# Loading each tile of x by two transfers of 64 rows in place of one of 128

### Which function is being tuned?

```python
h = gelu(gelu(cond @ W0 + b0) @ W1 + b1)
att = softmax(h @ W2 + b2)                                  # (128, 8)
agg_w = einsum('bk,koi->boi', att, weight[..., 0])
agg_b = att @ bias_k
flat = (einsum('boi,bih->boh', agg_w, x) + agg_b[:, :, None]).reshape(8192, 1024)
scores = softmax(flat @ router_weight.T + router_bias)
topk_w, topk_idx = top_k(scores, 8)
w_sum = topk_w.sum(axis=-1, keepdims=True)
w_dense = zeros((8192, 64)).at[arange(8192)[:, None], topk_idx].add(topk_w)
out = x + (flat * w_sum + w_dense @ expert_bias).reshape(x.shape)
```

### Which lines change?

A load of a tile becomes two transfers, rows 0 to 63 and then rows 64 to 127, issued one after the other on SyncE's queue. Both raise the slot's semaphore by 16, and the two waiting places wait for 32 for each tile in place of 16.

```diff
+LOAD_ROWS = [slice(0, C), slice(C, P)]
+LANDED = 16 * len(LOAD_ROWS)
...
             def load_x(j):
-                sp.dma_start(x_sb[:, j % SLOTS, :], x_tiles[j]).then_inc(x_loaded[j % SLOTS], 16)
+                for rows in LOAD_ROWS:
+                    sp.dma_start(x_sb[rows, j % SLOTS, :], x_tiles[j][rows, :]).then_inc(x_loaded[j % SLOTS], 16)
...
                     for k in (j, j + 1):
-                        dve.wait_ge(x_loaded[k % SLOTS], 16 * (k // SLOTS + 1))
+                        dve.wait_ge(x_loaded[k % SLOTS], LANDED * (k // SLOTS + 1))
...
             def turn_first(j):
-                pe.wait_ge(x_loaded[j], 16)
+                pe.wait_ge(x_loaded[j], LANDED)
```

### What does the profiler show before the change?

How to read it: one execution, slowest core, us unless ns; L and a number is a source line. 1 busy time by engine, 2 the same in 40 slices (tenths; PEclk the granted TensorE clock), 3 DMA queues, 4 the chain that set the end, 5 groups by cost and what they waited for, 6 DMA issues and landing times.

```text
span 231.6 us, 8045 instructions
## 1 busy us (share of the span) xinstructions
PE 219.3 (95%) x3514; PEld 122.5 (53%) x3514; DVE 147.5 (64%) x440; ACT 119.9 (52%) x132; POOL 34.3 (15%) x33
## 2 busy tenths in 40 slices
PE   3999999998999999999899999999999989999991
PEld 2897775453765545545544644554554725434330
DVE  2432889995699897589619892689639830770002
ACT  3537675345426523753357433734373427767662
POOL 2502203002402300140002400240012202000000
PEclk9999999999999999999999999999999999999997
DMA  6999999995970998699779999899974404485877
GB/s 166 378 413 323 345 406 404 413 360 204 366 245 3 358 367 319 237 364 376 299 267 328 368 383 334 294 353 369 349 294 184 178 8 183 185 339 207 345 287 277
DMA packets 19811, 68.76 MB, mean 297 GB/s; under 512 B 2430, under 2 KB 2944, under 8 KB 19776
## 3 DMA queue, kind: packets, MB, share of 16 engines
q1 hardware_dynamic: 19480, 68.17, 79.1%
q10 hardware_dynamic: 296, 0.07, 0.1%
HBM read 34.68 MB, written 33.55 MB: 295 GB/s over the span
## 4 chain that ended last, share of the span: by engine, by line
PE 84%; DVE 8%; ACT 2%; issue 2%; DMA 1%; ACTq 1%; DVEq 0%
PE out_ps L666 36%; PE p_ps L560 19%; PE p_ps L666 5%; PE p_ps L606 4%; DVE xT_sb L414 4%; PE p_ps L614 3%; PE p_ps L577 3%; PE p_ps L571 2%; PE p_ps L588 2%; PE out_ps L668 2%; DMA scores<-in_L_cond_b_dram 1%; PE out_ps L672 1%; ACT out_sb L304 1%; PE p_ps L594 1%; DVE out_sb L541 1%
## 5 line engine op out<-in xcount | busy, mean ns | idle before, releaser
L672 PE MATMUL out_ps<-x_sb,aT_own 64*64 64x512 f32 x228 | 106.2, 595 | 0.7 <-issue 0.7
L666 PE MATMUL out_ps<-x_sb,aT_own 64*64 64x512 f32 x228 | 105.9, 594 | 0.7 <-ACT out_sb L304 0.6
L304 ACT ACTIVATE out_sb<-out_ps,out_bias,w_sum 128x1024 f32<-128x1024 f32 (+1 forms) x57 | 65.8, 1194 | 47.4 <-PE out_ps L672 47.3
L668 PE MATMUL out_ps<-experts_sb,sT_sb 64*64 64x512 f32 x192 | 89.4, 598 | 0.0
L670 PE MATMUL out_ps<-experts_sb,sT_sb 64*64 64x512 f32 x192 | 89.4, 598 | 0.0
L414 DVE STREAM_TRANSPOSE xT_sb<-x_sb 128x1024 f32<-128x1024 f32 x56 | 64.8, 1214 | 23.5 <-DMA x_sb<-in_x_dram 23.5
L666 PEld LDWEIGHTS out_ps<-x_sb,aT_own 64*64 64x64 f32 x228 | 27.6, 133 | 54.8 <-issue 41.3
L560 PE MATMUL p_ps<-xT_sb,rT 32*64 32x256 f32 x1792 | 52.7, 377 | 1.8 <-issue 1.3
L560 PEld LDWEIGHTS p_ps<-xT_sb,rT 32*64 32x64 f32 x1792 | 40.2, 131 | 18.4 <-issue 12.6
L672 PEld LDWEIGHTS out_ps<-x_sb,aT_own 64*64 64x64 f32 x228 | 27.7, 132 | 2.1 <-issue 2.1
L251 POOL TENSOR_TENSOR z_halves<-z_halves 128x512 f32<-128x512 f32 x7 | 8.9, 1275 | 109.3 <-ACT z_halves L285 109.3
(11 more groups left out here) (111 smaller groups left out, 285.1 us busy)
## 6 DMA issues: line engine op xcount, KB each, us to landing
x_sb<-in_x_dram SPq DMA_DIRECT2D x64, 512.0 KB, 6.8
out_dram<-out_sb SPq DMA_DIRECT2D x62, 512.0 KB, 3.8
out_dram<-out_sb SPq DMA_DIRECT2D x4, 256.0 KB, 2.8
experts_sb<-n_L_ffn_expert_bias_dram SPq DMA_DIRECT2D x2, 256.0 KB, 13.6
out_sb<-L_ffn_router_weight_dram SPq DMA_DIRECT2D x1, 256.0 KB, 3.8
out_sb<-in_L_cond_weight_dram SPq DMA_DIRECT2D x4, 32.0 KB
out_sb<-in_cond_dram SPq DMA_DIRECT2D x1, 64.0 KB, 2.0
out_sb<-in_L_cond_W_dram SPq DMA_DIRECT2D x1, 64.0 KB
```

The lines of the kernel that those rows point to most:

```text
L304: nc.scalar.activation(out_sb[:, j % OT, cols], out_bank(j)[:, cols], ACT.Identity, bias=out_bias[:, j % KEEP:j % KEEP + 1], scale=w_sum[: ...
L666: nc.tensor.matmul(into[low, to_a], aT_own[low, own, :], x_sb[low, s, to_a], start=first, stop=last)
L668: nc.tensor.matmul(into[low, to_b], sT[high, own_high, low], experts_sb[high, to_b], start=first, stop=last)
L672: done = nc.tensor.matmul(into[high, to_b], aT_own[high, own, :], x_sb[high, s, to_b], start=first, stop=last)
```

### How long did it take before?

| what | value |
|---|---|
| median of 3 runs | 231.53 us (231.52 to 232.81) |
| the profiled execution's own time | 233.49 us |
| its span | 231.6 us |
| granted TensorE clock, mean of the core | 0.995 of full speed |
| TensorE busy | 219.3 us (95%) |
| VectorE busy | 147.5 us (64%) |
| ScalarE busy | 119.9 us (52%) |
| loads of x | 64 of 512 KB, median 6.8 us from issue to landing |
| stores of the output | 62 of 512 KB and 4 of 256 KB, medians 3.8 and 2.8 us |

### What was expected?

The prediction took TensorE to bound the kernel and added about half of 0.4 us or less at the last group and a few tenths elsewhere: 231.5 + 0.4 = 231.9 us, between 231.0 and 234.4.

### Faster or slower?

The edit cost 9.9% of the run time.

The changed kernel took 254.35 us (median of six runs, 253.18 to 256.42) against 231.53 us before: a ratio of 1.099, 95% interval 1.093 to 1.106. It is slower by 22.8 us, and the time lies far outside the range of the forecast.

A forecast was written before the change was run, and what follows sets the result against it.

The forecast's parts named there:

- TensorE bounds the kernel and its work is unchanged: Whole kernel: TensorE, busy 219.3 of 231.6 us, sets the time; the change leaves its work, bytes and row length alone.
- An added issue costs 0.5 to 1 us of SyncE, little of it on the path: SyncE's queue: 64 added issues take 32 to 64 us in all, mostly hidden as SyncE waits for finished output tiles.
- Arrival goes by bytes in a busy queue, so it hardly changes: Start, tiles two and later: issued about 1 us later, but DMA engines nine tenths busy, so bytes set arrival.
- At the start TensorE has earlier tiles to turn: Start of the kernel: TensorE still has earlier tiles to work on while later ones are issued about 1 us later.
- The tightest place is the last group, with 0.6 us of room: Last group, VectorE's scores to TensorE's next stage: a half issued 1 us later idles TensorE 0.4 us, probably half or less.
- a loop closing in every group: Later five groups, output-load-VectorE-TensorE loop: 0.6 us lost in each, 3 us, 234.5 us; slower by over 1% given 0.20.

### Why was the prediction wrong?

The forecast was 231.9 us, within 1% of before; the kernel took 254.35. The main cause: a transfer into 64 neighbouring partitions is written at little more than half the rate of one into all 128. With the DMA engines as busy as before, the core moved 236 GB/s from 12 to 20 us in place of 411. The neighbouring partitions are what matters, not the number of transfers, their issue or the rows that are read. With two transfers of 64 rows that take every second row and partition, the kernel took 232.05 us (231.54 before) and moved 409 GB/s from 30 to 34 us (407 before). With the very rows of the change read, but put into every second partition, it took 232.75 us in a single run. With as many and as large transfers as before, but into 64 neighbouring partitions, it took 266.35 us.

The Trainium skill, page "SBUF — State Buffer", section "Door 1: The DMA port swizzle (why `[64,N]` ≈ `[32,N]`)", says that partitions 0 to 63 reach only 8 of the 16 ports on the DMA side, and 64 to 127 the other 8, at 27.2 GB/s a port. By that rule 8 ports carry 218 GB/s, an estimate. The traces agree in size: 221 GB/s from 12 to 20 us where each transfer took one half of two tiles, and 236 with the halves of one tile in turn, 8% above the estimate. The same page's section "Can I just issue two DMAs to hit both halves?" answers no, with 6% gained in its own measurement. The trace agrees: lower and upper halves one behind the other in one queue moved 236 GB/s, 7% over the 221, and not the 411 of whole tiles.

Point by point:

- **TensorE bounds the kernel and its work is unchanged.** Right as to work (3514 matmuls in both), but TensorE's idle time went from 231.6 - 219.3 = 12.3 to 254.5 - 226.0 = 28.5 us. It did not stay the bound: of the chain of work that ended last TensorE had 84% before and 46% after. Its busy time grew by 6.7 us as well. One place shows how: after a wait of 5.36 us for VectorE, which waited for x, the granted clock averaged 0.71 from 46.9 to 52.0 us, between its levels of 1.2 and 2.4 GHz, and 128 matmuls took 5.12 us where they had taken 3.71.
- **An added issue costs 0.5 to 1 us of SyncE, little of it on the path.** Right as to the price: the median issue took 0.60 us. The rows given for it compare two issues in a free queue (0.58 us each) with two in a full one (about 1 us each); the first two whole tiles, in a free queue, took 1.11 us, so 0.56 each, and the claim holds. As to the path it holds only where the writes are fast. With even and odd rows all 64 added issues are there, the first store goes out 3.8 us after its tile was ready, and the kernel is no slower than before, within 0.4%. In the changed kernel the first store goes out as much after its tile, but then it lands 22.02 us later, and the chain that ended last runs through SyncE's issues up to 45.83 us.
- **Arrival goes by bytes in a busy queue, so it hardly changes.** This is the step that failed. It took the rate of the transfers as given and looked only at their number, their row length and their issue. A DMA share of nine tenths was read as a sign that the bytes set the pace at an unchanged rate; in truth the engines were just as busy at 236 GB/s as at 411. The rows used for the issue price, those of the two 64-row expert transfers, belonged to the very transfers under which the rate of the kernel before fell to 228 GB/s, and the rate was not looked at there.
- **At the start TensorE has earlier tiles to turn.** Nearly right for the first group: TensorE waited three times for x, 1.1 us in all, then 1.1 us for the experts, and its outputs began at 36.26 us in place of 34.72. The forecast had the later tiles issued about 1 us later, but the delays add up, and the experts, behind 12 tiles, were issued 9.1 us later; with even and odd rows they were 9.9 us later, and nothing was lost. It failed for the next group: the 26 tiles loaded ahead are 13.6 MB, by division 33 us at 411 GB/s and 58 us at 236. TensorE waited 5.36 us for VectorE and that for x. The first store, queued behind those loads, landed 22.02 us after its issue; ScalarE waited 2.45 us for its buffer, and TensorE 2.98 us for ScalarE. With the first 26 tiles loaded whole and only the later 38 in halves the kernel took 238.07 us, so halving the first 26 as well accounts for 254.35 - 238.07 = 16.3 of the 22.8 us.
- **The tightest place is the last group, with 0.6 us of room; a loop closing in every group would give 234.5 us.** The path was right: in the changed kernel TensorE waited 1.52 us there for VectorE's scores, and VectorE for x. The size was not: halving only the later tiles cost 6.5 us where the forecast's way to slower had 5 x 0.6 = 3 us. That sum was worked out from issue times, and the issues alone, with even and odd rows, cost nothing measurable; what it left out is the slower writes. Its 234.5 us also lay just outside the forecast's own range, which ended at 234.4.

What stays open: which partitions share a way into the memory was not mapped here; the runs only show 64 neighbours against every second one. Why halves in turn reach 236 and half of two tiles 221 GB/s was not measured either, nor how the 16.3 us of the first tiles divide between the waits for x, the late store and the lower clock.

### What carries over to other kernels?

Before splitting a load by rows, look at where it lands: two transfers of 64 neighbouring partitions took about 1.7 times the DMA time of one of 128 (236 against 411 GB/s), while a split that spreads each part across all partitions cost no measurable time here (232.05 against 231.54 us). Read a DMA share of 100% together with the GB/s beside it, since the engines here were as busy at 236 GB/s as at 411. And look in the trace of the kernel before for a transfer of the new shape: here two 64-row loads showed the new rate, 228 against 411 GB/s, before anything was changed.

### What did the runs show that was not expected?

- 64 partitions are not slow as such: 64 rows in every second partition moved 409 GB/s from 30 to 34 us, as fast as 128 rows (407 in the same window before the change), whether the rows read were neighbours or not.
- The halved loads delayed stores that were not changed at all: the first store, issued behind loads that took up to 23.3 us to land, took 22.02 us itself, where the median of the 512 KB stores before was 3.8 us.
- With even and odd rows the core moved only 338 GB/s, at a DMA share of 0.94, from 12 to 20 us, while the total time did not suffer. One issue every 0.67 us for 256 KB allows 389 GB/s; what held it below that is not shown.
